# Layer 0's queries from turned raw tokens and centred weights; residual additions on GpSimd

**Profile.** One profiled execution on the slowest core, in us unless ns is written; L12 is line 12 of the kernel. 1 busy time (PEld: TensorE's weight loads), 2 busy tenths in 40 slices (PEclk: granted clock), 3 DMA queues, 4 the chain that ended last, 5 costly groups with the idle time before them and its releaser, 6 DMA issues.

```text
span 79.9 us, 2551 instructions; the slowest of 8 cores (76.6 to 79.9 us)
## 1 busy us (share of the span) xinstructions
PE 69.9 (87%) x962; PEld 55.4 (69%) x962; DVE 58.6 (73%) x191; ACT 54.0 (68%) x146; POOL 41.9 (52%) x95
## 2 busy tenths in 40 slices
PE   4984299999989879997999797998999999999960
PEld 3762195549555757755595554796999999999960
DVE  3703952989997885698986989689479574859960
ACT  4300238899999999859678578799999588780400
POOL 7400689930091325395495977900678698821300
PEclk9999758999999999999999999999999999999999
DMA  0899930060000000000000000000000000000012
GB/s 5 188 227 292 360 118 5 12 254 0 8 4 8 0 4 0 8 0 4 0 8 0 0 8 0 0 8 0 0 0 0 8 4 0 0 4 0 0 48 92
DMA packets 1629, 3.35 MB, mean 42 GB/s; under 512 B 448, under 2 KB 976, under 8 KB 1488
## 3 DMA queue, kind: packets, MB, share of 16 engines
q1 hardware_dynamic: 1472, 3.05, 12.7%
q10 hardware_dynamic: 144, 0.13, 0.8%
HBM read 2.92 MB, written 0.26 MB: 40 GB/s over the span
## 4 chain that ended last, share of the span: by engine, by line
PE 63%; ACT 12%; DMA 8%; POOL 6%; DVE 4%; issue 4%; POOLq 0%
DMA early_sb<-in_early 8%; PE score_bank L457 8%; PE d_bank L840 5%; PE o_bank L840 4%; PE o_bank L503 4%; PE score_bank L479 4%; PE e_bank L359 3%; PE c_bank L417 3%; PE score_bank L743 3%; PE c_bank L779 3%; PE score_bank L779 2%; ACT probs_t L487 2%; POOL attend_rstd L184 2%; PE score_bank L780 2%; PE c_bank L780 2%
## 5 line engine op out<-in xcount | busy, mean ns | idle before, releaser
L465 DVE TENSOR_REDUCE neg_max<-score_bank 128x8 f32<-128x512 f32 x16 | 10.4, 677 | 2.6 <-PE score_bank L457 2.6
L473 DVE TENSOR_TENSOR shifted<-score_bank,neg_max 128x512 f32<-128x512 f32 x16 | 10.6, 683 | 0.1
L487 ACT ACTIVATE probs_t<-score_bank 128x512 f32<-128x512 f32 x16 | 9.5, 602 | 0.3
L813 POOL TENSOR_SCALAR up_one<-up_one 128x256 f32<-128x256 f32 x16 | 6.9, 430 | 5.4 <-ACT up_one L793 4.4
L479 PE MATMUL score_bank<-early_sb,shifted 128*128 128x128 f32 x64 | 9.6, 275 | 0.0
L479 PEld LDWEIGHTS score_bank<-early_sb,shifted 128*128 128x128 f32 x64 | 7.3, 141 | 2.5 <-DVE shifted L473 1.7
L191 ACT ACTIVATE xn<-early_sb,attend_shift_by,attend_rstd 128x128 f32<-128x128 f32 x8 | 3.8, 493 | 7.6 <-POOL attend_shift_by L187 7.5
L182 POOL TENSOR_TENSOR attend_var_eps<-attend_moments,eps 128x1 f32<-128x1 f32 x8 | 1.5, 192 | 11.6 <-DVE attend_moments L178 11.6
L820 DVE SCALAR_TENSOR_TENSOR silu<-silu,score_bank 128x256 f32<-128x256 f32 x16 | 6.1, 417 | 2.0 <-PE score_bank L743 1.4
L830 DVE TENSOR_TENSOR act_e<-silu,up_one 128x256 f32<-128x256 f32 x16 | 6.9, 460 | 0.0
L503 PEld LDWEIGHTS o_bank<-v_bd,probs_t 128*32 128x32 f32 x512 | 5.1, 110 | 2.3 <-ACT probs_t L487 1.7
(11 more groups left out here) (189 smaller groups left out, 213.8 us busy)
## 6 DMA issues: line engine op xcount, KB each, us to landing
w_gate_up<-in_gate_up SPq DMA_DIRECT2D x1, 1024.0 KB, 10.2
w_down<-in_down SPq DMA_DIRECT2D x1, 512.0 KB, 3.5
w_sq<-in_squares SPq DMA_DIRECT2D x1, 448.0 KB, 7.4
keys_sb<-in_keys_in SPq DMA_DIRECT2D x1, 338.5 KB, 6.2
early_sb<-in_early SPq DMA_DIRECT2D x1, 320.0 KB, 6.6
out<-early_sb SPq DMA_DIRECT2D x2, 128.0 KB, 1.9
early_sb<-in_early ACTq DMA_DIRECT2D x1, 128.0 KB, 6.4
bo_rows<-in_row_bo SPq DMA_DIRECT2D x1, 64.0 KB, 7.1
```

Source lines behind the costliest of these rows:

```text
L465: dve.tensor_reduce(neg_max[:, i, s * HALF:(s + 1) * HALF], by_score(score_banks[i % 2][s][:]), AX.X, ALU.max, negate=True).then_inc(max_d ...
L473: dve.tensor_tensor(by_score(shifted[i % 2][:, s]), by_score(score_banks[i % 2][s][:]), neg_max[:, i, s * HALF:(s + 1) * HALF].unsqueeze(2 ...
L487: act.activation(probs_t[i % 2][:, s * PAIRS:(s + 1) * PAIRS, :], score_banks[i % 2][s][:].rearrange("p (n t) -> p n t", t=P), ACT.Exp, sc ...
L813: pool.tensor_scalar(up_one[k][:], up_one[k][:], LIMIT + 1.0, 1.0 - LIMIT, ALU.min, ALU.max).then_inc(clipped, 1)
```

**Old kernel.**

| what | before |
|---|---|
| median of 2 runs | 81.61 us (81.09 to 82.13) |
| the profiled execution | 81.68 us, span of its slowest core (core 4) 79.9 us |
| spans of cores 0 to 7 | 79.8, 76.7, 77.1, 76.6, 79.9, 76.9, 77.8, 77.4 us |
| mean granted TensorE clock of cores 0 and 4 / of the others | 0.979 / 0.997 to 1.000 |
| PE, DVE, ACT, POOL busy on core 4 | 69.9, 58.6, 54.0, 41.9 us |
| chain that ended last, by engine | PE 63%, ACT 12%, DMA 8%, POOL 6%, DVE 4% |

**Reference program.**

```python
def _layernorm(x): return (x - mean(x)) / sqrt(var(x) + 1e-5)

def _L0_xattn_ref(query, key, value, Wq, Wk, Wv):
    q, k, v = split(query @ Wq.T), split(key @ Wk.T), split(value @ Wv.T)
    attn = softmax(q @ k.T / sqrt(8), axis=-1)
    return merge(attn @ v)

def _L0_ffn_ref(x, W_r, W_k, W_v, mu_r, mu_k):
    xr = mu_r * x + (1.0 - mu_r) * x_prev
    xk = mu_k * x + (1.0 - mu_k) * x_prev
    return sigmoid(xr @ W_r.T) * (square(relu(xk @ W_k.T)) @ W_v.T)

x = x + _L0_xattn_ref(_layernorm(x), ctx_1024, ctx_1024, L0_xattn_Wq, L0_xattn_Wk, L0_xattn_Wv)
x = x + _L0_ffn_ref(_layernorm(x), L0_ffn_W_r, L0_ffn_W_k, L0_ffn_W_v, L0_ffn_mu_r, L0_ffn_mu_k)
x = x + _L1_xattn_ref(_layernorm(x), ctx_1024, ctx_1024, ...)   # the same attention with biases and Wo
x = x + _L1_ffn_ref(_layernorm(x), ...)                         # router, top 2 of 8 experts, gate/up, down
```

**Change tried.** Layer 0's queries no longer come from normalised tokens. The host hands over the tokens turned (features on partitions) and a centring matrix, the identity less 1/128. One matmul centres the query weights, one projects tile 0 and one the three other tiles, straight from the turned raw tokens. The factor 1/sqrt(var + eps) of each token is put in later: `scale_max` multiplies the maxima by it, and `shift` multiplies the scores by it as it adds them. Layer 0's eight steps of normalising and transposing tokens for the queries are gone; four measurements (mean, variance, factor) stay. The first loads are cut up anew: `early` (ScalarE's queue) is 192 KB, and on SyncE's queue stand `keys_in` (146.5 KB), the first tile of x (64 KB), `near` with identity, context and turned tokens of tiles 1 to 3 (448 KB), the value weights (64 KB), and the rest of x (192 KB), then the squares as before. GpSimd adds the attention and the mixing output of layer 0 to the tokens (`add_attention`, `add_mix`), and scales the mixing weights, the value weights with the factor 0.5 among them. The lists of all four engines are in a new order, also in layer 1 and the experts; the first stretch of each is shown.

```diff
+KEY_COLS = COL_CONTEXT + P
+COL_FIRST_QUERIES = D
+COL_FIRST_TURNED = COL_FIRST_QUERIES + D
+EARLY_COLS = COL_FIRST_TURNED + P
+COL_NEAR_CONTEXT = P
+COL_NEAR_TURNED = COL_NEAR_CONTEXT + (TILES - 1) * P
+NEAR_COLS = COL_NEAR_TURNED + (TILES - 1) * P
...
+            def offset(pool, n):
                 pool.wait_ge(rstd_done, n + 1)
                 pool.tensor_scalar(shift_by[:, n:n + 1], moments[:, n, 0:1], rstd[:, n:n + 1], -1.0, ALU.mult, ALU.mult).then_inc(shift_done, 1)
             def apply(act, n, t):
-                act.wait_ge(shift_done, n + 1)
-                act.activation(target[n][:], x_all[:, t, :], ACT.Identity, bias=shift_by[:, n:n + 1], scale=rstd[:, n:n + 1]).then_inc(normed, 1)
...
+                act.wait_ge(shift_done, t + 1)
+                act.activation(target[t][:], x_all[:, t, :], ACT.Identity, bias=shift_by[:, n:n + 1], scale=rstd[:, n:n + 1]).then_inc(normed, 1)
...
+        def scale_mix_weights(pool):
+            pool.wait_ge(squares_loaded, 16)
+            pool.tensor_scalar(one_less_mu[:], cols[:, COL_MU_R:COL_MU_K + 1], -1.0, 1.0, ALU.mult, ALU.add).then_inc(one_less_ready, 1)
             for i, name in enumerate(("L0_ffn_W_r", "L0_ffn_W_k")):
-                dve.tensor_scalar(w_mix[:, i, 0, :], weight[name], cols[:, COL_MU_R + i:COL_MU_R + i + 1], None, ALU.mult).then_inc(mix_weights, 1)
-            dve.wait_ge(one_less_ready, 1)
+                pool.tensor_scalar(w_mix[:, i, 0, :], weight[name], cols[:, COL_MU_R + i:COL_MU_R + i + 1], None, ALU.mult).then_inc(mix_weights, 1)
+            pool.wait_ge(one_less_ready, 1)
             for i, name in enumerate(("L0_ffn_W_r", "L0_ffn_W_k")):
-                dve.tensor_scalar(w_mix[:, i, 1, :], weight[name], one_less_mu[:, i:i + 1], None, ALU.mult).then_inc(mix_weights, 1)
+                pool.tensor_scalar(w_mix[:, i, 1, :], weight[name], one_less_mu[:, i:i + 1], None, ALU.mult).then_inc(mix_weights, 1)
+        def halve_mix_values(pool):
+            pool.wait_ge(squares_loaded, 16)
+            pool.tensor_scalar(w_half[:], weight["L0_ffn_W_v"], 0.5, None, ALU.mult).then_inc(values_halved, 1)
...
-        KEY_PIECES = [(0, slice(0, 1), o_bank), (0, slice(1, TILES), d_bank), (1, slice(0, TILES), d_bank)]
+        KEY_PIECES = [(0, slice(0, 1), o_bank, 0), (0, slice(1, TILES), d_bank, 0), (1, slice(0, 1), d_bank, 0), (1, slice(1, TILES), d_bank, P)]
...
+        def measure_first(dve, t):
+            dve.wait_ge(x_rest_loaded if t else x_first_loaded, 16)
+            first_measure(dve, t, t)
+        def measure_second(dve, t):
+            dve.wait_ge(mixed_in, t + 1)
+            attend_measure(dve, t, t)
+        def apply_second(act, t):
+            attend_apply(act, t, t)
...
+        def centre_queries(pe):
+            pe.wait_ge(early_loaded, 16)
+            pe.matmul(c_bank[:, 0:P], centre, Wq[0], start=True, stop=True).then_inc(wq_ready, 1)
+        def copy_centred(act):
+            act.wait_ge(wq_ready, 1)
+            act.copy(w_centred[:], c_bank[:, 0:P]).then_inc(wq_copied, 1)
+        QUERY_PIECES = [(slice(0, 1), early_sb[:, COL_FIRST_TURNED:]), (slice(1, TILES), near_sb[:, COL_NEAR_TURNED:])]
+        def project_first_queries(pe, c):
+            tiles, turned = QUERY_PIECES[c]
+            if c == 0:
+                pe.wait_ge(wq_copied, 1)
             else:
+                pe.wait_ge(near_loaded, 16)
+                pe.wait_ge(q_copied, 1)
+            pe.matmul(c_bank[:, tiles.start * P:tiles.stop * P], w_centred[:], turned, start=True, stop=True).then_inc(q_ready, 1)
+        def copy_first_queries(act, c):
+            act.wait_ge(q_ready, c + 1)
+            tiles = QUERY_PIECES[c][0]
+            act.copy(q_first[:, tiles.start * P:tiles.stop * P], c_bank[:, tiles.start * P:tiles.stop * P]).then_inc(q_copied, 1)
+        def turn_tokens(pe, t):
+            pe.wait_ge(attend_normed, t + 1)
+            pe.wait_ge(q_copied, 2 + t)
+            pe.transpose(c_bank[:, 0:P], xn[t][:], ident[:]).then_inc(xt_ready, 1)
...
+        def scale_max(dve, t):
+            i = RUN_OF[0, t]
+            dve.wait_ge(max_done, 2 * (i + 1))
+            dve.wait_ge(first_rstd_done, t + 1)
+            dve.tensor_scalar(neg_scaled[:, t, :], neg_max[:, i, :], first_rstd[:, t:t + 1], None, ALU.mult).then_inc(max_scaled, 1)
         def shift(dve, i, s):
-            dve.wait_ge(max_done, 2 * i + s + 1)
+            l, t = RUN_AT[i]
             if i >= 2:
                 dve.wait_ge(shifted_turned, 2 * (i - 2) + s + 1)
-            dve.tensor_tensor(by_score(shifted[i % 2][:, s]), by_score(score_banks[i % 2][s][:]),
-                              neg_max[:, i, s * HALF:(s + 1) * HALF].unsqueeze(2).to_broadcast([P, HALF, SEQ]), ALU.add).then_inc(shifted_ready, 1)
+            out, scored = by_score(shifted[i % 2][:, s]), by_score(score_banks[i % 2][s][:])
+            if l == 0:
+                dve.wait_ge(max_scaled, t + 1)
+                dve.scalar_tensor_tensor(out, scored, first_rstd[:, t:t + 1], neg_scaled[:, t, s * HALF:(s + 1) * HALF].unsqueeze(2).to_broadcast([P, HALF, SEQ]),
+                                         ALU.mult, ALU.add).then_inc(shifted_ready, 1)
+            else:
+                dve.wait_ge(max_done, 2 * i + s + 1)
+                dve.tensor_tensor(out, scored, neg_max[:, i, s * HALF:(s + 1) * HALF].unsqueeze(2).to_broadcast([P, HALF, SEQ]), ALU.add).then_inc(shifted_ready, 1)
...
-        def add_attention(dve, t):
+        def add_attention(pool, t):
             i = RUN_OF[0, t]
-            dve.wait_ge(attn_ready, i + 1)
-            dve.tensor_tensor(x_all[:, t, :], x_all[:, t, :], attn[i][:], ALU.add).then_inc(attended[0], 1)
+            pool.wait_ge(attn_ready, i + 1)
+            pool.tensor_tensor(x_all[:, t, :], x_all[:, t, :], attn[i][:], ALU.add).then_inc(attended[0], 1)
...
-            pe.matmul(MIX_BANKS[t][:, COL_KV], k_act[t][:], weight["L0_ffn_W_v"], start=True, stop=True).then_inc(kv_ready, 1)
+            if t == 0:
+                pe.wait_ge(values_halved, 1)
+            pe.matmul(MIX_BANKS[t][:, COL_KV], k_act[t][:], w_half[:], start=True, stop=True).then_inc(kv_ready, 1)
         def finish_mix(dve, t):
             dve.wait_ge(kv_ready, t + 1)
             dve.scalar_tensor_tensor(mix_out[t][:], tanh_r[t][:], 1.0, MIX_BANKS[t][:, COL_KV], ALU.add, ALU.mult).then_inc(gated, 1)
-            dve.wait_ge(gated, t + 1)
-            dve.scalar_tensor_tensor(x_all[:, t, :], mix_out[t][:], 0.5, x_all[:, t, :], ALU.mult, ALU.add).then_inc(mixed_in, 1)
+        def add_mix(pool, t):
+            pool.wait_ge(gated, t + 1)
+            pool.tensor_tensor(x_all[:, t, :], x_all[:, t, :], mix_out[t][:], ALU.add).then_inc(mixed_in, 1)
...
                 sp.dma_start(keys_sb[:], keys_in).then_inc(keys_loaded, 16)
-                sp.dma_start(early_sb[:, COL_X + D:], early[:, COL_X + D:]).then_inc(rest_loaded, 16)
+                sp.dma_start(x_sb[:, 0:D], x_in[:, 0:D]).then_inc(x_first_loaded, 16)
+                sp.dma_start(near_sb[:], near).then_inc(near_loaded, 16)
+                sp.dma_start(w_first_values[:], first_values).then_inc(values_loaded, 16)
+                sp.dma_start(x_sb[:, D:], x_in[:, D:]).then_inc(x_rest_loaded, 16)
...
                 warm_up(pe, 4)
+                project_keys(pe, 0)
+                centre_queries(pe)
                 hold_clock(pe, 1)
                 hold_clock(pe, 1)
-                project_keys(pe, 0)
-                project_keys(pe, 1)
-                turn_tokens(pe, 0)
-                project_values(pe, 0)
-                project_queries(pe, 0)
-                hold_clock(pe, 1)
+                project_first_queries(pe, 0)
                 hold_clock(pe, 1)
                 hold_clock(pe, 1)
                 scores(pe, 0)
+                project_keys(pe, 1)
+                project_first_queries(pe, 1)
+                project_values(pe, 0)
+                hold_clock(pe, 1)
+                hold_clock(pe, 1)
+                scores(pe, 1)
+                turn_shifted(pe, 0, 0)
+                turn_shifted(pe, 0, 1)
                 project_keys(pe, 2)
-                turn_tokens(pe, 1)
-                hold_clock(pe, 1)
-                project_queries(pe, 1)
-                turn_shifted(pe, 0, 0)
-                turn_tokens(pe, 2)
-                scores(pe, 1)
-                turn_shifted(pe, 0, 1)
-                project_queries(pe, 2)
-                project_values(pe, 1)
+                project_keys(pe, 3)
...
-                act.dma_start(early_sb[:, 0:COL_X + D], early[:, 0:COL_X + D]).then_inc(early_loaded, 16)
+                act.dma_start(early_sb[:], early).then_inc(early_loaded, 16)
                 load_exp(act)
-                apply_run(act, 0)
-                copy_tokens(act, 0)
+                copy_centred(act)
+                copy_first_queries(act, 0)
                 copy_keys(act)
-                copy_queries(act, 0)
+                copy_first_queries(act, 1)
```

(180 more changed lines are left out.)

323 lines of the change are left out of this document (135 added, 188 removed).

**Forecast.** Where the change acts, the kernel was taken as bound by latency first, then by ScalarE and VectorE. Minus 3.7, plus 1.3, minus 1.3 and plus 0.6 summed to minus 3.1 us: 78.5 us, range 76.6 to 80.6.

**After the run.** Slower: a run takes 1.2% more time than it did.

| | before | after |
|---|---|---|
| median, lowest to highest | 81.29 us (80.11 to 83.39, 10 runs) | 81.93 us (81.72 to 83.15, 11 runs) |
| ratio to before | | 1.0118, 95% interval 1.0076 to 1.0161 |
| spans of cores 0 to 7, profiled execution | 79.8, 76.7, 77.1, 76.6, 79.9, 76.9, 77.8, 77.4 us | 78.6, 78.1, 78.4, 78.3, 79.0, 77.9, 78.5, 79.1 us |
| median span of all cores at a mean clock of 0.995 or more | 77.3 us (54 spans) | 78.5 us (64 spans) |
| median span of all cores under 0.985 | 79.5 us (8 spans) | 80.0 us (16 spans) |

The two rows of median spans are worked out from recorded executions in the fast state alone, on which the ratio rests too; those of before are of the executions beside the first experiments, which took 81.54 us in the median. The kernel became 1.2% slower, where 78.5 us was forecast.

What follows compares the result with a forecast made beforehand.

Steps and rivals of the forecast that it cites:

- The early start: Layer 0, landing to first scores: two small matmuls and two copies, values after; scores at about 9.3 us, minus 3.7.
- What was given back before the first shift: VectorE, layer 0: both maxima and the keys of tile 1 come before the first shift, giving back about 1.3 us.
- ScalarE's relief: Crowded stretch, 20 to 28 us: ScalarE is rid of four normalisations and some copies, minus 1.3 us.
- The additions on GpSimd: Additions: 0.46 us each instead of 0.29 on VectorE, with a handover; two or three on the chain, plus 0.6 us.
- The pass-through to the end: Experts keep TensorE busy 9.69 of 10 us, so what is won ahead of them should reach the end nearly whole.
- The other side: GpSimd's in-order list, late loads, clock longer at 0.5: tiles about 1 us later, 83.5 us; slower by over 2%: 0.08.

Runs made afterwards that it cites:

- the first experiments: Against the kernel before: only the new loads, early queries and late factor, 81.57 us; only the additions and weight scaling on GpSimd, 83.38 us.

**Why the prediction was wrong.**

**The main cause.** The kernel was forecast at 78.5 us and took 81.93 us. The step of the forecast that failed is one that it left out: the step that makes raw tokens usable, multiplying the row maxima by each token's factor 1/sqrt(var + eps) before the scores are shifted, was given no price. With only these four operations of 128x16 left out, the changed kernel took 78.55 us, 4.1% less than before (interval 3.2 to 4.9%) and 3.4 us less than with them. With only the new loads, the early queries and the late factor, and the rest as before, the kernel took 81.57 us with the four multiplications and 79.93 us without. On a core at full clock they took 0.98, 0.22, 1.13 and 0.35 us. The two long ones stood on the path to the end, between the maxima and the shifts of tiles 0 and 2, and ended with GpSimd's key buildings. With the multiplications put on ScalarE the kernel took 80.13 us, so waiting for GpSimd is about two fifths to a half of their cost; the rest is the step itself or its handovers. Their cost is also more than their 2.68 us of busy time: with them, the slowest core ran part of the time at 1.2 GHz in 9 of 10 executions, without them no core did.

That the kernel without them lands on the forecast's 78.5 us is luck. The forecast had no term for the clock, and its other terms missed on both sides, as follows.

**Why they were long.** The Trainium skill, "SBUF — State Buffer", section "SBUF: two separate sides", says that VectorE's second read and write port pair is GpSimd's as well, and that whichever starts first holds it for its whole instruction. By that rule the trace agrees: the long multiplications, of 0.98 to 1.15 us, end 0.02 to 0.04 us after a GpSimd operation. The Trainium skill, "VectorE: DVE Perf Modes", section "What auto-detection actually checks", has an operation with one source use both ports when source and destination lie in SBUF and their outermost sizes are even or equal. The multiplication of the maxima is of that kind, with 16 columns in and 16 out; the shift beside it reads its scores from PSUM: it took 0.74 us in the mean over eight and none of them is drawn out to GpSimd's end.

**The early start: it came, but its size was that of one core.** The forecast was that the first scores come 3.7 us earlier, at 9.3 instead of 13.03 us. They came at 6.40 to 7.66 us. But 13.03 us was the start on a core whose loads landed late and whose clock was down; on the cores at full clock before, it was 8.71 to 10.59 us. Core 4, the late one, gained 5.4 us; the six cores at full clock gained 1.9 to 3.7 us, core 7 1.9 us. The forecast took the worst core's profile as the kernel's, and what that core gains beyond the others does not show in the time once they are the slowest.

**What was given back before the first shift: too small.** The forecast allowed 1.3 us for tile 1's keys ahead of the first shift. On core 7 the gap from the start of the scores to the start of the first shift grew from 1.82 to 4.63 us, by 2.8 us. On the chain stand the projection of the keys behind the scores, their copy, their building on VectorE, and 0.91 us of the multiplication; without the multiplication, 1.9 us of the 2.8 are left.

**ScalarE's relief: it came, but did not reach the end.** The forecast counted 1.3 us for four normalisations and copies less. On core 7 ScalarE is busy 52.0 instead of 54.1 us, 2.1 us less, but the chain of waits after runs more through VectorE (26% of the span, 15% before, same core), which is busy 58.6 instead of 60.1 us. The additions that left VectorE were in part replaced by the multiplications with their waits, and by shifts of 0.74 instead of 0.68 us.

**The additions on GpSimd: priced rightly, but not what came with them.** The forecast was 0.6 us for two or three of them. The addition is 0.46 us on the chain, as it was priced. Not priced were the scalings of the mixing weights, 1.18 us for two on GpSimd against 0.48 us on VectorE, ahead of tile 0's addition. With additions and scalings alone on GpSimd and everything else as before, the kernel took 83.38 us beside 81.54 us. In the new order this is not a loss by itself: without the multiplications of the maxima, the kernel with GpSimd's additions and the new order took 78.55 us, and the one with the additions on VectorE and mostly the old order 79.93 us.

**The pass-through to the end: right.** The forecast was that what is won ahead of the experts reaches the end nearly whole. What was lost there did: from layer 1's first scores 2.2 us late to 1.7 us at the end between the two cores 7.

**The other side.** The forecast named GpSimd's list and a longer stretch at low clock during the loads as the way to 83.5 us. The list was a cost in the order of before. The low clock came, on the slowest core of 9 of 10 executions, but the one profile of the changed kernel has none, so its place there is not shown. In the kernel with only the new loads, the early queries and the late factor it lay between 20 and 28 us, behind stretches in which VectorE and ScalarE were nearly full and TensorE was not.

What stays open: what the new order of the lists does by itself. The one run on it, with tile 0's mixing earlier in the lists, also put tile 2's later, and took 85.59 us. The early start alone cost nothing (81.57 us beside 81.54 us) and GpSimd's part alone 1.8 us; together that would be more than 81.93 us, which speaks for the new order, but that is argued, not shown. That the low clock is a consequence of the multiplications, and not only goes with them, rests on leaving them out in two kernels, where the low clock went (no core of 32 spans) or became rarer (6 of 24 instead of 71 of 80).

**What to carry to other kernels.**

Moving a factor past a matmul to start earlier creates a small operation on the critical path; price it where it lands, with what the neighbour engine does at that moment, and ask whether it is needed at all (a softmax does not need its maximum exact, only near enough that the exponentials stay in range). Before summing terms from a profile of the slowest core, look whether the other cores show them. Waits ahead of TensorE can cost more than their own length: here four operations of 2.68 us together cost 3.4 us, and TensorE's clock fell on some cores with them and on none without.

**What the hardware showed that was not expected.**

- An operation of 128x16 on VectorE took up to 1.15 us instead of 0.22 us while GpSimd was at work; 24 of 32 were held in some measure, each to within 0.04 us of the end of a GpSimd operation. Of those held longest, half began just before one GpSimd operation ended and lasted over the next one too (from 18.46 us, over a boundary at 18.5 us, to 19.59 us on core 0). The kernel before paid for it too: two scalings of 128x128 on VectorE took 1.34 us on core 7, while GpSimd built keys, and 0.48 us on cores 0 and 4. A subtraction with two inputs of 128x16, ahead of the experts, took 0.66 us instead of 0.17 us in the kernel after, while GpSimd split weights.
- A stretch at 1.2 GHz cost a core about 1.5 us in the changed kernel (80.0 against 78.5 us), and the cores it came to varied from execution to execution. Where traces show it, it followed low activity of TensorE, but not always: core 4 after was busy 0.95 of 2 us from 20 to 22 us and 0.96 from 24 to 26 us and stayed at 1.00, while core 5 of the kernel with only the new loads, the early queries and the late factor, busy 0.95 and 0.97 of 2 us in a row, fell to 0.50.
- The new loads and the shorter path behind them evened out the cores: first scores from 8.71 to 12.96 us before, from 6.40 to 7.66 us after. No run tells the two apart. The spread of the spans fell from 2.1 to 3.1 us before to 1.2 to 2.3 us after. All the same the kernel did not gain: the median slowest span went from 79.65 to 80.1 us, as the typical core lost 1.2 us.
